# An adaLN transformer block: the cast of h, the normalisation of the attention output and its split moved between engines and steps

### What does this kernel compute?

```python
h = _layernorm(x) * (1 + ca) + sa                 # ca, sa, ga, ...: rows of silu(c) @ wmod, per sequence
kv_latent = h @ w_kv_down                         # 256 -> 64
k = concat(kv_latent @ w_kv_up_k, rope(h @ w_k_rope))      # per head
q = concat(h @ w_q_down @ w_q_up, rope(h @ w_q_rope))
v = kv_latent @ w_kv_up_v
attn = softmax(q @ k.T / sqrt(32)) @ v            # per head
x = x + ga * (attn @ w_out)
h = _layernorm(x) * (1 + cb) + sb
x = x + gb * (fwht(silu(h @ W1.T) * (h @ W3.T)) @ W2.T)
```

### Which lines change?

ScalarE instead of VectorE casts h to its high part, in the same two steps. `normalise_attn` moves from VectorE to GpSimd. The first half of the attention output of a sequence is split in the next sequence's steps instead of at the end of its own (step 15 remains in the last sequence); the second half is cast in tile (6, 2) instead of (7, 0). On the DMA queue the wait for the low part of the first half moves behind the spreading of the second half's inverses, and each spreading waits for the load of the one before it. `modulate` reads its columns from `mod_t` during the attention part, so that the copy to `mod_now` remains in the feed-forward layer alone.

```diff
@@ DMA queue (sync)
                 wait(sp, recip_done, DT * (n + 1) if i else DT * n + 1)
+                wait(sp, inv_loaded, 16 * (DT * n + i))
                 sp.dma_start(inv_dram..., sums[:, :, :]).then_inc(inv_sent, 16)
...
                 if k.prev:
-                    wait(sp, attn_lo_done, DT * (k.b - 1) + 1)
                     spread_inverses(k.b - 1, 1)
...
+                if k.prev:
+                    wait(sp, attn_lo_done, DT * (k.b - 1) + 1)
                 if k.cur:
                     part_pv(k.b, 0)
@@ ScalarE, body
-                        if (s, j) == (7, 0) and k.prev:
+                        if s in (1, 2) and j == 0:
+                            h_hi_part(k.b + 1, s - 1)
+                        if (s, j) == (3, 0) and k.prev:
+                            attn_hi_part(k.b - 1, 0)
+                        if (s, j) == (6, 2) and k.prev:
                             attn_hi_part(k.b - 1, 1)
-                        if (s, j) == (15, 2) and k.cur:
+                        if (s, j) == (15, 2) and k.ffn:
                             attn_hi_part(k.b, 0)
...
-                    modulate(k.b + 1, n, bank)
+                    part = 1 if k.ffn else 0
+                    wait(act, mod_sb, 2 * (part + 1))
+                    modulate(n, bank, mod_t[:, 0 if k.ffn else k.b + 1, 4 * part:4 * part + 4])
@@ VectorE
-                        if s in (1, 2) and j == 0:
-                            h_hi_part(k.b + 1, s - 1)
...
-                        if (s, j) == (6, 3) and k.prev:
-                            normalise_attn(k.b - 1, 1)
...
-                        if (s, j) == (13, 1) and k.cur:
-                            normalise_attn(k.b, 0)
...
-            def h_hi_part(n, i):
-                wait(dve, h_ready, DT * n + i + 1)
-                nc.vector.tensor_copy(h_hi[:, i, :], h_raw[:, i, :]).then_inc(h_hi_done, 1)
...
-                    if first_body and m == 3:
-                        normalise_attn(B - 1, 1)
@@ GpSimd
+            def normalise_attn(n, i):
+                wait(pool, inv_loaded, 16 * (DT * n + i + 1))
+                nc.gpsimd.tensor_tensor(attn[:, i, :], attn[:, i, :], inv[:, i, :], ALU.mult).then_inc(norm_done, 1)
...
                 h_lo_parts(k.b + 1)
+                if k.prev:
+                    attn_lo_part(k.b - 1, 0)
                 if k.nxt:
...
                 if k.prev:
+                    normalise_attn(k.b - 1, 1)
                     attn_lo_part(k.b - 1, 1)
...
                 if k.cur:
+                    normalise_attn(k.b, 0)
+                if k.ffn:
                     attn_lo_part(k.b, 0)
...
                 if first_body:
+                    normalise_attn(B - 1, 1)
                     attn_lo_part(B - 1, 1)
```

More of the change, by code:

```diff
@@ L662, in _, with modulate @@
             nc.scalar.copy(flat(wb_hi[:, :, :]), wb_raw[:, :]).then_inc(w_hi_done, 1)
-            def modulate(n, i, bank):
-                if i == 0:
-                    wait(act, mod_copied, n + 1)
+            def modulate(i, bank, columns):
                 nc.scalar.activation(h_raw[:, i, :], ps[:, bank, :], ACT.Identity,
-                                     scale=mod_now[:, 2 + i:3 + i], bias=mod_now[:, i:i + 1]).then_inc(h_ready, 1)
+                                     scale=columns[:, 2 + i:3 + i], bias=columns[:, i:i + 1]).then_inc(h_ready, 1)
             def h_hi_part(n, i):
@@ L768, in body2 @@
                     if m == transpose_at(first_body) + 1 and nxt:
-                        n = b + (B + 1)
                         if first_body:
@@ L773, in body2 @@
                             act.wait_ge(res_done, TT * b)
+                        wait(act, mod_copied, b + 1)
                         for i in range(DT):
                             wait(act, t_full, DT * b + i + 1)
-                            modulate(n, i, OB + i)
+                            modulate(i, OB + i, mod_now)
                 if nxt:
@@ L820, in _ @@
             modulation(0, MISC)
-            dve.wait_ge(mod_sb, 2)
-            nc.vector.tensor_copy(mod_now[:, :], mod_t[:, 0, 0:4]).then_inc(mod_copied, 1)
             def guarded_gates():
@@ L835, in guarded_gates, with layer_norm @@
                                                op0=ALU.max, op1=ALU.mult).then_inc(gate_sb, 1)
-            def layer_norm(n, at, part, t):
+            def layer_norm(n, at, part, t, modulated=False):
                 if t < TT:
@@ L844, in layer_norm @@
                 else:
-                    aggregates(n, (at, part))
+                    aggregates(n, (at, part) if modulated else None)
             def invert_sums(n, i):
@@ L850, in invert_sums @@
                 nc.vector.reciprocal(sums[:, :, :], sums[:, :, :]).then_inc(recip_done, 1)
-            def normalise_attn(n, i):
-                wait(dve, inv_loaded, 16 * (DT * n + i + 1))
-                nc.vector.tensor_tensor(attn[:, i, :], attn[:, i, :], inv[:, i, :], ALU.mult).then_inc(norm_done, 1)
             def gate_attn(n, i, bank):
@@ L986, in body2 @@
                         for t in range(TT + 1):
-                            layer_norm(b + (B + 1), b + 1, 1, t)
+                            layer_norm(b + (B + 1), b + 1, 1, t, True)
                 for t in range(TT):
```

### What did one profiled run look like?

The page is one execution under the profiler, slowest core; times in us unless marked ns, Lnnn a source line. Parts: engine busy times, 40 slices in busy tenths (PEclk is TensorE's granted clock), DMA queues, the critical chain, the costliest instruction groups (busy, mean ns, idle before and its releaser), DMA issues.

```text
span 898.4 us, 12408 instructions
## 1 busy us (share of the span) xinstructions
PE 833.1 (93%) x4324; PEld 552.7 (62%) x4324; DVE 575.5 (64%) x966; ACT 453.2 (50%) x835; POOL 386.7 (43%) x290
## 2 busy tenths in 40 slices
PE   2679989999999999999998998999899999999997
PEld 2346544554555554555554554447889889889887
DVE  2677767878868877888878878756443343343432
ACT  1116755756747656656666666766242332332421
POOL 7672354364464463563464364034334133232311
PEclk9759999999999999999999998999999999999999
DMA  5493643553453363363363463500011000000000
GB/s 168 54 202 42 88 57 61 82 66 60 74 74 60 66 82 49 63 96 49 62 93 48 68 85 49 172 26 24 8 30 30 0 29 29 0 29 26 3 30 24
DMA packets 40528, 52.99 MB, mean 59 GB/s; under 512 B 12360, under 2 KB 23880, under 8 KB 40480
## 3 DMA queue, kind: packets, MB, share of 16 engines
q1 hardware_dynamic: 40224, 52.11, 33.8%
q10 hardware_dynamic: 256, 0.26, 0.2%
HBM read 16.39 MB, written 4.47 MB: 23 GB/s over the span
## 4 chain that ended last, share of the span: by engine, by line
PE 75%; DVE 13%; DMA 8%; POOL 2%; issue 1%; ACT 1%; POOLq 0%; DVEq 0%
PE ps L476 26%; PE ps L588 12%; PE ps L580 11%; PE ps L502 11%; PE ps L648 10%; DMA inv<-inv_dram 6%; DVE maxima L927 4%; DVE h_hi L922 3%; DVE attn L855 2%; PE ps L539 2%; DMA inv_dram<-sums 1%; PE ps L482 1%; POOL stack L1040 1%; DVE rope_s L941 1%; DMA stack<-neg_max 1%
## 5 line engine op out<-in xcount | busy, mean ns | idle before, releaser
L927 DVE TENSOR_REDUCE maxima<-ps 128x1 f32<-128x512 f32 x512 | 321.0, 681 | 85.7 <-PE ps L580 83.4
L710 ACT ACTIVATE probs<-ps 128x512 f32<-128x512 f32 x512 | 272.5, 605 | 154.4 <-PE ps L588 153.8
L580 PE MATMUL ps<-stack 112*128 112x512 f32 x512 | 215.3, 427 | 29.6 <-DVE maxima L927 29.3
L588 PE MATMUL ps<-stack 113*128 113x512 f32 x512 | 219.1, 432 | 4.5 <-DMA stack<-neg_max 3.2
L588 PEld LDWEIGHTS ps<-stack 113*128 113x128 f32 x512 | 98.4, 193 | 138.0 <-ACT probs L710 59.9
L502 PE MATMUL ps<-probs,v_ones 128*32 128x512 f32 x1024 | 144.3, 637 | 0.0
L580 PEld LDWEIGHTS ps<-stack 112*128 112x128 f32 x512 | 101.3, 199 | 67.7 <-DVE maxima L927 48.5
L758 ACT ACTIVATE silu_sb<-ps 128x512 f32<-128x512 f32 x64 | 38.2, 597 | 165.1 <-PE ps L476 165.1
L1049 POOL CAST stack<-rope_rows 48x4096 fp32r<-48x4096 f32 x32 | 115.4, 3617 | 8.4 <-DMA rope_rows<-r_hi 7.6
L968 DVE TENSOR_TENSOR hid<-ps,silu_sb 128x512 f32<-128x512 f32 x64 | 44.2, 690 | 91.6 <-PE ps L476 85.8
L1025 POOL TENSOR_TENSOR h_lo<-h_raw,h_hi 128x512 fp32r<-128x512 f32 x32 | 40.6, 1279 | 106.9 <-ACT h_hi L673 81.5
(11 more groups left out here) (110 smaller groups left out, 1083.3 us busy)
## 6 DMA issues: line engine op xcount, KB each, us to landing
stack<-parts SPq DMA_DIRECT2D x96, 256.0 KB, 7.5
x<-x_in SPq DMA_DIRECT2D x8, 512.0 KB, 12.0
attn<-pv_sb SPq DMA_DIRECT2D x32, 128.0 KB
inv<-inv_dram SPq DMA_DIRECT2D x16, 256.0 KB
out<-x SPq DMA_DIRECT2D x7, 512.0 KB, 3.1
gate_now<-gates_dram SPq DMA_DIRECT2D x16, 128.0 KB, 4.3
wmod_sb<-wmod SPq DMA_DIRECT2D x1, 1024.0 KB, 9.9
rope_rows<-r_hi SPq DMA_DIRECT2D x32, 32.0 KB, 2.0
```

What stands on the lines that cost most here:

```text
L580: nc.tensor.matmul(ps[:, MAXB + max_turn[at], :], stack[mg][0:MROW, j, 0, qt * P:(qt + 1) * P], stack[mg][0:MROW, j, 1, :], start=True, st ...
L588: nc.tensor.matmul(ps[:, SCB + sc_turn[at], :], stack[g][0:MROW + 1, j, 1, kt * P:(kt + 1) * P], stack[g][0:MROW + 1, j, 0, :], start=True ...
L710: nc.scalar.activation(probs[:, s % 2, j, :], ps[:, SCB + sc_turn[J * s + j], :], ACT.Exp, scale=SCALE).then_inc(exp_done, 1)
L927: nc.vector.tensor_reduce(out=maxima[mg % 2][:, qt, j:j + 1], in_=ps[:, MAXB + max_turn[at], :], axis=AX.X, op=ALU.max).then_inc(max_free, 1)
```

### How long did it take before?

| what | value |
|---|---|
| time, median of 3 runs | 899.56 us (895.75 to 904.61) |
| the profiled execution's own time | 900.36 us |
| its span | 898.4 us |
| TensorE (PE) busy | 833.1 us, 93% |
| VectorE (DVE) busy | 575.5 us, 64% |
| ScalarE (ACT) busy | 453.2 us, 50% |
| GpSimd (POOL) busy | 386.7 us, 43% |
| mean granted TensorE clock | 0.96 |

### Did it help?

New time over old: 0.9553, so faster.

The changed kernel takes 859.29 us (median of 4 runs, 857.39 to 862.86) against 899.65 us (895.75 to 904.61) for the kernel before in the same comparison: a ratio of 0.9553, 95% interval 0.9493 to 0.9613, 40.4 us less. The span of its profiled execution is 855.7 us against 898.4 us, and the mean granted TensorE clock 0.98 against 0.96.

A forecast was written before the change was run, and what follows sets the result against it. Up to about 600 us, VectorE's holds were taken to stop TensorE through three PSUM banks. Of 7.0 us of holds, 4.4 would return; taking 4.3 us for each of seven sequences saves 30 us: 869 us, between 857 and 884.

The forecast's parts named there:

- The main cause: Attention part: VectorE's cast of h and multiplication delay freeing PSUM banks, stopping TensorE; about 7.0 us of holds a sequence.
- the cast loses about 2.1 us a sequence: VectorE's cast of h: two steps holding it last 9.13 us, an equal step 3.51; 2.1 of its 3.35 us lost.
- the multiplication's hold: VectorE's multiplication by the inverse sums: 2.08 us plus 1.55 us DMA wait a sequence, scaled by the cast's loss ratio.
- a second estimate of the whole: TensorE idle time put down to VectorE's reductions in the attention part: 3.85 us a sequence.
- the feed-forward part keeps its time: Feed-forward part: claimed no change in its time.
- ScalarE's two casts cost little: ScalarE gains two casts in steps where it already modulates h, priced at a few tenths of a microsecond.
- The way to a slower kernel: GpSimd waits for inverses, holding the next sequence up 6 us where 4 return: 914 us; chance of slower 0.04.

### Why was the prediction right, and where it was too small?

The prediction said 869 us with a range of 857 to 884; measured were 859.29 us, 40.4 us less than before where 30 were expected.

The main cause was the one named: in each of seven sequences VectorE, whose reductions free the PSUM banks for TensorE, stood still twice, at the cast of h and at the multiplication by the inverse sums. TensorE's idle time in front of the matmuls that need these banks fell from 29.3 to 1.3 us. Each cause was shown by a run. With the cast of h alone put back on VectorE the changed kernel took 870.9 us, and with GpSimd's long copy moved from beside that cast 860.2 us. With the multiplication alone put back on VectorE it took 883.3 us, and with the first half's multiplication two steps later, where the inverses had come and GpSimd was idle, 860.4 us. With only the engines changed and all the rest of the change left out it took 861.1 us.

That the cast loses about 2.1 us a sequence was near: 10.7 us over seven sequences, 1.5 us each, while the multiplication is off VectorE, and by the medians 16.6 us, 2.4 us each, while it is on it.

The step that was mis-sized is the multiplication's hold. The prediction took the 2.08 us of one multiplication in the chain of waits, added 1.55 us of waiting for the DMA, and scaled both by what TensorE had lost at the cast, 2.1 of 3.35. By that the multiplication was worth 2.3 us a sequence; the runs say 22.9 to 24.1 us, 3.3 to 3.4 us each. The 2.08 us was a short case: the next sequence's multiplication lasted 3.73 us, and a row on record with the prediction, four multiplications in 7.2 us, leaves 2.9 us for each long one when the two short ones take 0.68. How much of this hold is the wait for the DMA of the inverses and how much GpSimd's work no run separates.

The prediction also left out what TensorE's clock costs. It took TensorE's idle time in front of the matmuls that need a bank, 3.85 us a sequence, as a second estimate of the whole. In the profiled executions the idle time fell by 21.1 us in all, less than seven times 3.85 us, and the busy time for the same matmuls fell by another 21.6 us, for which the prediction has no term. At one hold of the kernel before the trace shows how: after 2.22 us of idling the granted clock of the next 4 us was 0.57, and eight matmuls that last 1.06 us took 1.89. That does not follow every hold. With the multiplication alone put back the granted clock stayed at 1.00 over the hold that was looked at, and TensorE's busy time rose by 9.6 us; with the cast alone put back it rose by 2.2 us. That the 859.29 us still fell inside the range, 2.3 us above its low end, is owed to the width of the range: half of the gain came by a way that was not in the sum.

That the feed-forward part keeps its time held: 288.4 us against 290.1. That ScalarE's two casts cost little held: with the cast on VectorE and GpSimd's copy out of its way the time was 860.2 us, no better than with the cast on ScalarE. The wait of the score matmuls for the DMA of the maxima grew from 3.2 to 8.6 us, and it is 10.5 us with the cast on VectorE and the copy moved, so ScalarE's casts are not its cause.

The way to a slower kernel, GpSimd standing still for the inverses ahead of work for the next sequence, is half there: GpSimd waits for that DMA 11.6 us in all. But TensorE's waits that are put down to GpSimd come to 1.2 us in all, against 1.1 before. The 6 us a sequence that the prediction gave this way come from no row.

### What carries over to other kernels?

When an operation lasts several times the shortest duration of its own kind (here 3.43 us against 0.41), look at what the neighbouring engine does in the same microseconds: it may be held, not slow. It then need not go to a slower engine; here a place in the same engine's order where the neighbour is idle and the input has come gave the same (860.2 and 860.4 us against 859.3). A hold on the way of TensorE can cost slow matmuls as well as idle time, so compare TensorE's busy time for the same number of matmuls too, and don't expect the costs of two holds to add up.

### What did the runs show of the hardware?

VectorE's cast of 128x512 from SBUF to SBUF lasted 0.41 to 0.42 us with GpSimd idle and 3.43 us when it began 0.45 us into GpSimd's copy of 3.59 us. A multiplication with both inputs in SBUF was held beyond the end of the copy that it met: it began at 255.16 us, the copy ended at 256.82, and it ended at 258.77, with further operations of GpSimd behind the copy, although it lasts 0.68 us alone. VectorE's reductions from PSUM kept their 0.68 us throughout: of the 512 in the kernel before, some of them beside the same copies, the longest lasted 0.69 us.
